# Last stage by 128-row tiles, with the scaled forms made by ScalarE and the residual added by VectorE

**Profiler page.** One profiled execution on the slowest core, in us unless ns is written; L12 is line 12 of the kernel. 1 busy time (PEld: TensorE's weight loads), 2 busy tenths in 40 slices (PEclk: granted clock), 3 DMA queues, 4 the chain that ended last, 5 costly groups with the idle time before them and its releaser, 6 DMA issues. The chain is left out here.

```text
span 1591.2 us, 29871 instructions
## 1 busy us (share of the span) xinstructions
PE 1415.6 (89%) x10926; PEld 1142.6 (72%) x10926; DVE 1015.6 (64%) x1583; ACT 751.6 (47%) x1911; POOL 460.1 (29%) x483
## 2 busy tenths in 40 slices
PE   6997799999999999869999669999689999995477
PEld 6997798888988988557787558888466666663233
DVE  4352477677777675542323267786278999987894
ACT  4320277677677677731112021221167777774353
POOL 0010010101101100001011013243378888885255
PEclk9998899999999999989999879999899999998688
DMA  6642565365355545564544231200132222220022
GB/s 232 210 161 80 102 147 127 86 143 137 88 140 119 128 106 124 176 221 133 190 155 171 81 134 64 80 17 10 48 85 61 61 61 59 62 59 1 10 96 106
DMA packets 134146, 169.94 MB, mean 107 GB/s; under 512 B 28805, under 2 KB 106437, under 8 KB 134038
## 3 DMA queue, kind: packets, MB, share of 16 engines
q1 hardware_dynamic: 134038, 168.41, 37.8%
HBM read 84.84 MB, written 33.19 MB: 74 GB/s over the span
## 5 line engine op out<-in xcount | busy, mean ns | idle before, releaser
L1115 ACT ACTIVATE a_prob<-a_psS,a_negmax 128x256 f32<-128x256 f32 x512 | 236.7, 482 | 157.7 <-DVE a_negmax L1038 157.5
L1038 DVE TENSOR_REDUCE a_negmax<-a_psS 128x4 f32<-128x1024 f32 x128 | 154.3, 1206 | 68.4 <-PE a_psS L931 66.3
L860 POOL COPY a_recip<-a_recip_head 128x256 f32<-128x256 f32 x64 | 25.6, 400 | 529.9 <-DVE a_recip_head L1083 529.9
L941 PE MATMUL a_psT<-ident,a_prob 128*128 128x128 f32 x1024 | 137.1, 278 | 13.6 <-issue 6.2
L906 PE MATMUL a_psQ<-a_xT_hi,wq_hi 128*128 128x256 f32 x456 | 135.4, 297 | 0.4
L941 PEld LDWEIGHTS a_psT<-ident,a_prob 128*128 128x128 f32 x1024 | 116.1, 143 | 22.5 <-issue 13.1
L1132 ACT COPY a_probT<-a_psT 128x512 f32<-128x512 f32 x208 | 115.5, 608 | 33.7 <-PE a_psT L941 32.8
L906 PE MATMUL a_psQ<-a_xT_lo,wq_hi 128*128 128x256 f32 x456 | 127.7, 280 | 0.0
L906 PE MATMUL a_psQ<-a_xT_hi,wq_lo 128*128 128x256 f32 x456 | 127.5, 280 | 0.0
L1115 ACT ACTIVATION_READ_ACCUMULATOR a_prob<-a_psS,a_negmax 128x1 f32 x512 | 108.9, 213 | 0.0
L1290 PE MATMUL p_psY<-p_w_hi,p_o_hi 128*128 128x512 f32 x256 | 103.0, 402 | 2.5 <-DVE p_o_lo L1318 2.5
(11 more groups left out here) (232 smaller groups left out, 3566.6 us busy)
## 6 DMA issues: line engine op xcount, KB each, us to landing
a_q_stack<-a_q_hi SPq DMA_DIRECT2D x128, 128.0 KB, 2.6
a_q_stack<-a_q_lo SPq DMA_DIRECT2D x128, 128.0 KB, 2.9
c_raw<-lay_ctxT SPq DMA_DIRECT2D x16, 512.0 KB, 5.0
rows<-in_x SPq DMA_DIRECT2D x8, 1024.0 KB, 6.5
scratch_o<-a_oT SPq DMA_DIRECT2D x64, 128.0 KB, 2.1
p_o_lo<-scratch_o SPq DMA_DIRECT2D x8, 1024.0 KB, 5.5
p_x<-in_x SPq DMA_DIRECT2D x8, 1024.0 KB, 7.6
scratch_x<-p_x SPq DMA_DIRECT2D x8, 1024.0 KB, 4.0
```

Of the source, the lines that this page charges most:

```text
L860: nc.gpsimd.tensor_copy(recip[:, t % 2], recip_head[:, t % 2].unsqueeze(3).broadcast_to([P, TT, JH0, HD0])).then_inc(recip_ready, 1)
L941: last = nc.tensor.transpose(psT[:, kt, j * P:(j + 1) * P], prob[:, n % 2, j, kt * P:(kt + 1) * P], ident[:, :])
L1038: nc.vector.tensor_reduce(negmax[:, n % 2, :], psS[:, bank:bank + 2, :].rearrange("p a (j k) -> p (a j) k", k=S), AX_X, ALU.max, negate=Tr ...
L1115: last = nc.scalar.activation(prob[:, n % 2, j, :], psS[:, 2 * (n % 2) + j // 2, (j % 2) * S:(j % 2 + 1) * S], ACT.Exp, bias=negmax[:, n % ...
```

**Starting point.**

| what | us |
|---|---|
| median of 3 runs (1594.08 to 1596.73) | 1594.15 |
| the profiled execution's own time | 1592.97 |
| its span in the trace | 1591.2 |
| first row of the last stage's VectorE work on the tiles starts at | 1478.76 |
| last residual add of GpSimd (1.26 us long) starts at | 1585.35 |

**Task.**

```python
def _L1_ffn_ref(x, weight):
    x2 = x.reshape(-1, K)
    x_scale = _compute_scale(x2)                 # 448 / max(|x2|)
    w_scale = _compute_scale(weight)
    x_fp8 = _quantize_fp8(x2, x_scale)           # clip(x2 * scale, -448, 448) -> float8_e4m3fn
    w_fp8 = _quantize_fp8(weight.T, w_scale)
    out = jnp.matmul(x_fp8.astype(jnp.float32), w_fp8.T.astype(jnp.float32))
    return (out * (1.0 / x_scale * (1.0 / w_scale))).reshape(B, S, N)
...
x = x + jnp.tanh(g_ffn[1]) * _L1_ffn_ref(_layernorm(x, axis=-1), L1_ffn_weight)
```

**Patch.** The stage works on 16 tiles of 128 rows instead of 8 batches, written out without loops. ScalarE makes both forms of a tile (scaled, and scaled times 2^20) straight from the stream with a scale and an offset per row, up to three tiles ahead, and copies the transposed blocks in one piece. VectorE forms magic, adds and subtracts it, does no clip, and two tiles later scales each half of the products from PSUM and adds the residual in one instruction. GpSimd adds nothing. TensorE transposes tile k+1 between the two halves of tile k. A DMA of 512 KB stores each tile, with four output buffers. In the diff, removed lines that stand in the listing above are left out in longer runs.

```diff
@@ -2207,6 +2207,7 @@
+    TILES, Y_SLOTS, AHEAD = B * TT, 4, 3
     with ExitStack() as es:
         def sb(name, shape, dt=F32):
             return es.enter_context(nc.sbuf_tensor("q_" + name, shape, dt))
@@ -2215,42 +2216,40 @@
             return es.enter_context(nc.semaphore("q_" + name))
         ident16 = sb("ident16", [P, P], BF16)
-        factor = sb("factor", [P, B, TT])
+        factor = sb("factor", [P, 2, B, TT])
+        offset = sb("offset", [P, 2, B, TT])
         out_scale = sb("out_scale", [P, 1])
...
+        scaled = sb("scaled", [P, AHEAD, D])
+        shifted = sb("shifted", [P, AHEAD, D])
+        magic = sb("magic", [P, 2, D])
+        total = sb("total", [P, 2, D])
+        xq = sb("xq", [P, 2, D], BF16)
+        xqT = sb("xqT", [P, 2, D], BF16)
+        y = sb("y", [P, Y_SLOTS, D])
         psT = es.enter_context(nc.psum_tensor("q_psT", [P, 2, 2 * HALF_N], BF16))
-        psY = es.enter_context(nc.psum_tensor("q_psY", [P, 4, HALF_N], F32))
+        psY = es.enter_context(nc.psum_tensor("q_psY", [P, 2, 2, HALF_N], F32))
         ident_ready = sem("ident_ready")
         factors_ready, out_scale_ready = sem("factors_ready"), sem("out_scale_ready")
-        scaled_ready, shifted_ready, magic_ready = sem("scaled_ready"), sem("shifted_ready"), sem("magic_ready")
-        total_ready, rounded, quantised = sem("total_ready"), sem("rounded"), sem("quantised")
-        psT_full = sem("psT_full")
-        xqT_ready = sem("xqT_ready")
-        psY_full = sem("psY_full")
-        y_scaled = sem("y_scaled")
+        shifted_ready, magic_ready = sem("shifted_ready"), sem("magic_ready")
+        total_ready, rounded = sem("total_ready"), sem("rounded")
+        psT_full, xqT_ready, psY_full = sem("psT_full"), sem("xqT_ready"), sem("psY_full")
         y_ready = sem("y_ready")
-        y_stored = [sem(f"y_stored{u}") for u in range(2)]
+        y_stored = [sem(f"y_stored{m}") for m in range(Y_SLOTS)]
         block = es.enter_context(nc.Block())
+        def rows_of(k, cols=slice(0, D)):
+            return x[:, k // TT, k % TT, cols]
         @block.sync
         def _(sp):
...
+            for k in range(TILES):
+                sp.wait_ge(y_ready, 2 * (k + 1))
+                sp.dma_start(out[k // TT, k % TT * P:(k % TT + 1) * P, :], y[:, k % Y_SLOTS, :]
+                             ).then_inc(y_stored[k % Y_SLOTS], 16)
+            for m in range(Y_SLOTS):
+                sp.wait_ge(y_stored[m], 16 * (TILES // Y_SLOTS))
         @block.gpsimd
         def _(pool):
@@ -2258,53 +2257,36 @@
             nc.gpsimd.partition_all_reduce(quant.all_max[:, 0:1], quant.part_max[:, 0:1], P, ABSMAX
                                            ).then_inc(quant.all_done, 1)
             nc.gpsimd.tensor_copy(ident16[:, :], sh.ident[:, :]).then_inc(ident_ready, 1)
...
         @block.tensor
         def _(pe):
             pe.wait_ge(ident_ready, 1)
...
+            def transposes(k):
+                pe.wait_ge(rounded, k + 1)
+                if k >= 2:
+                    pe.wait_ge(xqT_ready, k - 1)
+                for kt in range(KT):
+                    last = nc.tensor.transpose(psT[:, k % 2, kt * P:(kt + 1) * P], xq[:, k % 2, kt * P:(kt + 1) * P],
+                                               ident16[:, :])
+                last.then_inc(psT_full, 1)
+            def products(k, h):
+                if k >= 2:
+                    pe.wait_ge(y_ready, 2 * (k - 2) + h + 1)
+                for kt in range(KT):
+                    last = nc.tensor.matmul(psY[:, k % 2, h, :], xqT[:, k % 2, kt * P:(kt + 1) * P],
+                                            quant.weight[:, kt, h * HALF_N:(h + 1) * HALF_N],
+                                            start=(kt == 0), stop=(kt == KT - 1))
+                last.then_inc(psY_full, 1)
+            transposes(0)
+            for k in range(TILES):
+                pe.wait_ge(xqT_ready, k + 1)
+                products(k, 0)
+                if k + 1 < TILES:
+                    transposes(k + 1)
+                products(k, 1)
         @block.vector
         def _(dve):
@@ -2312,93 +2294,85 @@
             nc.vector.tensor_reduce(quant.part_max[:, 0:1], quant.row_max[:, :, :].rearrange("p b t -> p (b t)"), AX_X,
                                     ALU.max).then_inc(quant.part_done, 1)
             quant.scale_of(nc, dve, 0, 2).then_inc(quant.steps, 1)
-            nc.vector.tensor_scalar(factor[:, :, :], quant.rstd[:, :, :], quant.scale[:, 0:1], None, ALU.mult
+            nc.vector.tensor_scalar(factor[:, 0], quant.rstd[:, :, :], quant.scale[:, 0:1], None, ALU.mult
                                     ).then_inc(factors_ready, 1)
+            nc.vector.tensor_scalar(factor[:, 1], quant.rstd[:, :, :], quant.scale[:, 0:1], FP8_SHIFT, ALU.mult, ALU.mult
+                                    ).then_inc(factors_ready, 1)
+            dve.wait_ge(factors_ready, 2)
+            for m in range(2):
+                nc.vector.scalar_tensor_tensor(offset[:, m], quant.mean[:, :, :], -1.0, factor[:, m], op0=ALU.mult, op1=ALU.mult
+                                               ).then_inc(factors_ready, 1)
             dve.wait_ge(quant.steps, 7)
             nc.vector.tensor_tensor(out_scale[:, :], quant.inverse[:, 0:1], quant.inverse[:, 1:2], ALU.mult
                                     ).then_inc(quant.steps, 1)
             dve.wait_ge(quant.steps, 8)
             nc.vector.tensor_tensor(out_scale[:, :], out_scale[:, :], sh.gates[:, 3:4], ALU.mult).then_inc(out_scale_ready, 1)
...
+            dve.wait_ge(out_scale_ready, 1)
+            def exponent(k):
+                if k >= 2:
+                    dve.wait_ge(rounded, k - 1)
+                dve.wait_ge(shifted_ready, k + 1)
+                fp8_magic(nc, magic[:, k % 2, :], shifted[:, k % AHEAD, :]).then_inc(magic_ready, 1)
+            def add_exponent(k):
+                dve.wait_ge(magic_ready, k + 1)
+                fp8_add_magic(nc, total[:, k % 2, :], magic[:, k % 2, :], scaled[:, k % AHEAD, :]).then_inc(total_ready, 1)
+            def round_tile(k):
+                dve.wait_ge(total_ready, k + 1)
+                if k >= 2:
+                    dve.wait_ge(psT_full, k - 1)
+                fp8_minus_rounded(nc, xq[:, k % 2, :], magic[:, k % 2, :], total[:, k % 2, :]).then_inc(rounded, 1)
+            def finish(k):
+                if k >= Y_SLOTS:
+                    dve.wait_ge(y_stored[k % Y_SLOTS], 16 * (k // Y_SLOTS))
+                for h in range(2):
+                    cols = slice(h * HALF_N, (h + 1) * HALF_N)
+                    dve.wait_ge(psY_full, 2 * k + h + 1)
+                    nc.vector.scalar_tensor_tensor(y[:, k % Y_SLOTS, cols], psY[:, k % 2, h, :], out_scale[:, 0:1], rows_of(k, cols),
+                                                   op0=ALU.mult, op1=ALU.add).then_inc(y_ready, 1)
+            exponent(0)
+            for k in range(TILES):
+                add_exponent(k)
+                if k + 1 < TILES:
+                    exponent(k + 1)
+                round_tile(k)
+                if k >= 2:
+                    finish(k - 2)
+            for k in range(TILES - 2, TILES):
+                finish(k)
         @block.scalar
         def _(act):
...
+            act.wait_ge(factors_ready, 4)
+            def scale(k):
+                b, t = k // TT, k % TT
+                if k >= AHEAD:
+                    act.wait_ge(total_ready, k - AHEAD + 1)
+                for m, dst in enumerate((scaled, shifted)):
+                    last = nc.scalar.activation(dst[:, k % AHEAD, :], rows_of(k), ACT.Identity, bias=offset[:, m, b, t:t + 1],
+                                                scale=factor[:, m, b, t:t + 1])
+                last.then_inc(shifted_ready, 1)
+            def copy_transposed(k):
+                act.wait_ge(psT_full, k + 1)
+                if k >= 2:
+                    act.wait_ge(psY_full, 2 * (k - 1))
+                nc.scalar.copy(xqT[:, k % 2, :], psT[:, k % 2, :]).then_inc(xqT_ready, 1)
+            for k in range(AHEAD):
+                scale(k)
+            copy_transposed(0)
+            for k in range(TILES):
+                if k + AHEAD < TILES:
+                    scale(k + AHEAD)
+                if k + 1 < TILES:
+                    copy_transposed(k + 1)
 _NAMES = {"wk": "L0_xattn_wk", "wv": "L0_xattn_wv", "wq": "L0_xattn_wq", "wo": "L0_xattn_wo", "ln_w": "L0_xattn_ln_w",
```

More of the change, by code:

```diff
@@ L2260, in _ @@
             nc.gpsimd.tensor_copy(ident16[:, :], sh.ident[:, :]).then_inc(ident_ready, 1)
[L2261 to L2270, removed]
         @block.tensor
@@ L2274, in _ @@
             pe.wait_ge(ident_ready, 1)
[L2276 to L2303, removed]
@@ L2305, in _ @@
-            with pe.Fori(0, PAIRS - 1) as i:
-                body(i, False)
-            body(PAIRS - 1, True)
+            def transposes(k):
[6 more added lines that the diff above has]
+                last.then_inc(psT_full, 1)
@@ L2363, in _ @@
+            exponent(0)
```

(18 more changed lines are left out.)

**Forecast.** VectorE was taken to bound the last stage: 1478.85 + 0.5 factor operations + 2.0 first forms + 70.4 VectorE + 2.5 fill + 2.5 end + 3.7 store gave span 1560.5, time 1563.5; forecast 1564 us, range 1556 to 1573.

**Outcome.** Faster: a run takes 1.8% less time than it did.

The kernel after takes 1566.97 us (median of 4 runs, 1565.56 to 1568.76), the kernel before in the same comparison 1595.1 us. The ratio is 0.9823, with a 95% interval of 0.9806 to 0.984: 28.1 us less.

The account below looks back on a forecast made before the run.

Parts of the forecast that it names:

- The main step: Last stage: VectorE is the limit, slowed beside GpSimd's adds (subtraction 2.24 us, not 1.22); with GpSimd silent, undisturbed durations hold.
- VectorE's sum: Last stage: magic 0.65, addition 1.18, subtraction 1.18, two scale-and-adds at 0.7 each; 4.4 us per tile, 70.4 for 16.
- Fill and end: Last stage: 2.5 us for filling the pipe, 2.5 at the end for the last tile's transposes, copy and products.
- The first two forms: Start of the last stage's tile work: ScalarE's first two forms take 2.0 us.
- The last store: End of the kernel: the last store takes 3.7 us, less than 4.6 before, as it is half as large.
- The other side: Last stage: VectorE-TensorE waits keep TensorE's clock at half, 8 us per tile, about 1621 us; chance of slower 0.03.

**Why the prediction was right.**

The prediction was 1564 us with a range of 1556 to 1573, against 1566.97 us measured. The main step held: GpSimd's residual adds slowed VectorE, which was the limit of the last stage, and the new arrangement silences GpSimd.

- **Main cause.** In the kernel before, the adds cut from 512 columns to one, nothing else changed, took 21.5 us off the time (1594.92 to 1573.46) and 23.7 off the 119.7 us of the last stage, and VectorE's operations there lasted 20.7 us less (that kernel leaves out most of the residual). Turned round, the new kernel with GpSimd adding again took 23.7 us more in the stage (5.91 us per tile instead of 4.19) and 15.0 more in the time. So taking away GpSimd's work from beside VectorE is worth about 24 of the 33.8 us that the stage lost, tried from either kernel. The Trainium skill's page "SBUF — State Buffer", section "Who interferes with whom", says that a VectorE operation with two SBUF inputs contends with a GpSimd operation that reads SBUF, and that one in a two-port mode does too, with the loser blocked. The traces agree with the first: with two SBUF inputs, subtractions went from 1.22 to up to 2.29 us beside adds in the old kernel, and additions to 1.85 in the new one with GpSimd adding. They agree with the blocking too: an add of one column takes 0.19 us while VectorE rests and 3.00 us beside two subtractions, until the second of them ends. Magic, with one such input, went from 0.69 to 1.76 us; its mode is not shown by the trace. (The prediction read 2.24 us per slow subtraction, half of a row of two that overlap; its sum does not use the figure.)

- **VectorE's sum.** It was put at 4.4 us per tile, 70.4 in all; it is 4.19, so 67.0. The miss is the overlap of successive operations: the starts show that a subtraction occupies 1.13 us, an addition 1.14, magic 0.60 and the two finishing operations 1.32 (from 1506.19 to 1510.38 us in the timeline), 0.08 or 0.09 us less than each row's duration, where 0.04 was assumed. VectorE as the limit is right: 38.00 of 38.00 us busy from 1506 to 1544 us, and with the scaled form given back to it alone a tile takes 4.92 us and the kernel 1572.8.

- **Fill and end.** They were put at 5.0 us of VectorE waiting or idling; measured are 5.6: from VectorE's first magic at 1487.82 us to its last operation's end at 1560.45 are 72.6 us, less 67.0. The first two forms take 2.5 us rather than 2.0, as ScalarE's operation with a scale and an offset per row takes 1.23 or 1.24 us where its plain multiplication took 1.05. The Trainium skill's page "ScalarE: Activation LUTs", section "What ACT_TABLE_LOAD costs", puts each such operand at about 93 ns; the 0.19 us for two agree. The last store takes 3.15 us after VectorE's last operation, put at 3.7.

- **The step that was missing.** Nothing ahead of the last stage was expected to move. The predicted span was 1560.5 us and the measured one 1563.6, and the sum for the stage alone would have given 89.0 us (1560.5 - 1471.47) where 85.9 were measured. Time was lost at the start of the kernel: GpSimd's first select, part of building the identity, waits 7.3 us, and the first large load is issued at 8.94 us instead of 4.31. With one GpSimd addition of 128x1 elements at the end of the last stage the load is issued at 4.30 us and the kernel takes 1561.6 us, not 1567.0. The explanation that fits: the all-reduce makes GpSimd change its loaded code. In the old kernel the first residual add paid the way back in the last stage (it starts 6.7 us behind its change of configuration), while nobody waited for GpSimd; with the adds gone the next execution pays it in its first microseconds. The two misses, 3.1 us less in the stage and 6.2 more ahead of it, cancel by half. That 1564 came within 3 us is therefore partly luck, though either miss alone would have left the time inside the range (about 1561 without the loss at the start, about 1570 without the gain in the stage). Of the 6.2, 4.6 are the start; 1.6 lie between the first load and the last stage, where the profiled executions of all eight kernels spread over 4.6 us (1466.6 to 1471.2), and have no cause here.

- **The other side.** The fear was that TensorE and VectorE, waiting for each other, keep TensorE at half clock, for 1621 us. The granted clock was 1.00 from 1501 to 1545 us: TensorE works 43.39 of 44.00 us there.

- **The parts.** VectorE finishing the products, alone, in the old batch-wise kernel, gave 9.8 us, and 13.3 in the stage. That is less than the 24 us of the adds' silence, because VectorE takes on 22.9 us of finishing operations. Making the scaled form on ScalarE is worth 5.8 us in the new kernel, and 7.5 in the stage. It relieves VectorE by 0.73 us per tile but makes it wait 4.1 us longer, 2.25 of them for the first two forms. From the old kernel with VectorE finishing the products to the new one the stage loses 20.5 us (106.4 to 85.9). The forms are 7.5 of them. An estimate from the traces puts 7.6 on the end (17.6 us behind the last subtraction with batches, 10.0 with tiles) and about 5.5 on the clip, VectorE's busy time for it. What the clip's removal, the 128-row steps and the unrolled loops bring was not tried one by one.

**What to carry to other kernels.**

An engine off the critical path can still cost its full price when it slows the engine that is on it: compare one form's duration with the neighbour busy and with it silent, and sum the difference over the stage before looking at waits. When GpSimd's last work of a kernel is taken away, look at the first microseconds of the next execution too: what it leaves loaded can decide when the kernel starts, and one small operation placed where nobody waits for it won that back here. Split a time difference at a landmark that both traces share, since misses of opposite sign hide in a total.

**What the runs showed that was not expected.**

- GpSimd's switch of code costs about 7 us on the way back from the all-reduce. The trace marks it by two MODIFY_POOL_CONFIG records of 11 to 76 ns and shows no work for the rest. The same records stand ahead of the first select in all eight kernels' profiles. The select waits 7.3 to 7.4 us in the four kernels that end with the all-reduce and the cast, and 0.2 to 0.5 us in the four where GpSimd adds something behind them: 32 adds of 512 columns (in the old and in the new kernel), 32 of one column, or a single small one. That the state passes from one execution to the next is inferred from this. The cast behind the all-reduce did not bring the old code back.
- The way in is on the path in both kernels: in the last stage VectorE waits 6.1 us for the all-reduce. An earlier stage of the old kernel has an all-reduce too; there the configuration is changed at 894.7 us, 7.9 us before its operand is ready, and VectorE waits 0.6 us. Changing it earlier in the last stage was not tried.
- Waiting goes both ways between VectorE and GpSimd. An add of 512 columns takes 1.26 us alone and up to 3.09 us beside VectorE in the old kernel. An add of one column takes 0.19 us while VectorE rests, but one beside two subtractions took 3.00 us: it ended at 1508.95 us, when the second subtraction did (1508.90). VectorE's subtractions have a mean of 1.218 us beside such adds. The adds of one column (minimum, median and maximum ns, first and last start):

```profile
L2268 POOL TENSOR_TENSOR q_y<-q_y,stream x32: 180/192/3005, 1505.8 to 1566.7; 128x1 f32<-128x1 f32 x32
```
